# Second expert network of a two-layer model: rows that carry their gate and return address, a shared expert read from the transposed tokens, tile loop unrolled

**Trace summary.** One profiled execution on the slowest core, in us unless ns is written; L12 is line 12 of the kernel. 1 busy time (PEld: TensorE's weight loads), 2 busy tenths in 40 slices (PEclk: granted clock), 3 DMA queues, 4 the chain that ended last, 5 costly groups with the idle time before them and its releaser, 6 DMA issues. The chain is left out here.

```text
span 2618.0 us, 42777 instructions
## 1 busy us (share of the span) xinstructions
PE 1933.7 (74%) x12612; PEld 1096.8 (42%) x12613; DVE 1801.6 (69%) x2690; ACT 1232.0 (47%) x2397; POOL 1058.5 (40%) x1372
## 2 busy tenths in 40 slices
PE   3788888743279994037988999899988974989950
PEld 2466666643035552023333333333333333755530
DVE  3477777776269995459888888888888834434433
ACT  2788888841012221114666666666666652222210
POOL 2588888861723334633332332333222202700026
PEclk9889999875689997568999999999999995999985
DMA  5232323332111111154554555454544303311123
GB/s 185 87 94 92 99 92 98 95 119 92 52 29 35 34 36 42 43 175 139 177 158 139 156 163 159 130 157 144 158 139 132 114 9 102 102 45 42 43 58 95
DMA packets 273929, 265.82 MB, mean 102 GB/s; under 512 B 24873, under 2 KB 223082, under 8 KB 273514
## 3 DMA queue, kind: packets, MB, share of 16 engines
q1 hardware_dynamic: 232186, 231.44, 28.8%
q0 software_dynamic: 8192, 16.79, 2.2%
q10 hardware_dynamic: 33392, 15.61, 2.1%
HBM read 155.81 MB, written 107.96 MB: 101 GB/s over the span
## 5 line engine op out<-in xcount | busy, mean ns | idle before, releaser
L2075 ACT ACTIVATE at_prob<-at_T 128x512 f32<-128x512 f32 x1024 | 555.6, 595 | 317.3 <-PE at_T L1989 225.8
L2137 DVE TENSOR_REDUCE at_part<-at_S 128x2 f32<-128x1024 f32 x512 | 616.2, 1221 | 11.0
L372 POOL TENSOR_TENSOR all_XN<-mb_h,mb_Crep 128x1024 f32<-128x1024 f32 x128 | 301.5, 2367 | 74.5 <-DVE mb_h L569 66.7
L2061 PE MATMUL at_AC<-at_prob,a_Vg 128*32 128x512 f32 x2048 | 273.6, 606 | 0.3 <-ACT at_prob L2075 0.2
L1989 PE MATMUL at_T<-all_ident,a_slab 128*128 128x128 f32 x1408 | 224.7, 286 | 0.0
L2135 DVE TENSOR_TENSOR at_S<-at_S,a_slab 128x400 f32<-128x400 f32 (+4 forms) x320 | 153.1, 478 | 85.9 <-PE at_S L1963 67.0
L1989 PEld LDWEIGHTS at_T<-all_ident,a_slab 128*128 128x128 f32 x1408 | 148.8, 141 | 80.1 <-issue 80.1
L1435 DVE TENSOR_TENSOR e_hid<-e_B,e_sl 128x352 f32<-128x352 f32 x102 | 53.5, 524 | 181.9 <-ACT e_sl L1395 181.5
L1176 POOL TENSOR_TENSOR e_hid<-e_t,e_sl 128x512 f32<-128x512 f32 x72 | 91.1, 1265 | 193.9 <-ACT e_sl L1149 193.9
L694 PE MATMUL mb_Y<-all_ident,all_XN 128*128 128x128 f32 x1024 | 147.2, 297 | 27.3 <-POOL all_XN L372 27.1
L465 ACT ACTIVATE mb_ub<-mb_uT,mb_BT 128x256 f32<-128x256 f32 x352 | 149.2, 496 | 38.6 <-DVE mb_uT L533 38.6
(11 more groups left out here) (275 smaller groups left out, 4104.9 us busy)
## 6 DMA issues: line engine op xcount, KB each, us to landing
skew<-at_qe SPq DMA_DIRECT2D x128, 400.0 KB, 3.0
a_slab<-skew SPq DMA_DIRECT2D x128, 400.0 KB, 3.6
mb_Crep<-mamba_bc SPq DMA_DIRECT2D x128, 256.0 KB, 3.2
e_xs<-ffn_rows ACTq DMA_DIRECT2D x174, 64.0 KB, 1.8
ffn_outs<-e_o SPq DMA_DIRECT2D x174, 64.0 KB, 1.5
mb_Brep<-mamba_bc SPq DMA_DIRECT2D x40, 256.0 KB, 3.6
ffn_rows<-all_zero SPq DMA_DIRECT2D x18, 512.0 KB, 5.3
a_Q<-qk_parts SPq DMA_DIRECT2D x64, 96.0 KB
```

The lines of the kernel that those rows point to most:

```text
L372: pool.tensor_tensor(hc[:, t % NK, :, :], h[:, t % NH, :, :], Crep[:, t % NC:t % NC + 1, :].broadcast_to([P, C, W]), ALU.mult).then_inc(s[ ...
L2061: last = pe.matmul(AC[STRIP * h:STRIP * (h + 1), :], Vg[:, x // 2 % 2, kt, h, :], prob[:, (32 * x + 4 * p + h) % NPROB, :], start=(p == 0) ...
L2075: nc.scalar.activation(prob[:, g % NPROB, :], T[:, m % 3, :], ACT.Exp).then_inc(s["t_done"], 1)
L2137: dve.tensor_reduce(part[:, q % 2, half, h:h + 2], S[:, n % 2, :, :], AX, ALU.max, negate=True).then_inc(s["s_done"], 1)
```

**Old kernel.**

| what | before |
|---|---|
| time, median of 3 runs | 2619.78 us (2615.39 to 2622.47) |
| profiled execution, its own time | 2619.69 us |
| its span | 2618.0 us |
| TensorE busy over the span | 1933.7 us (74%) |
| VectorE busy | 1801.6 us (69%) |
| ScalarE busy | 1232.0 us (47%) |
| GpSimd busy | 1058.5 us (40%) |
| SyncE-issued DMA queue q1, moved | 231.44 MB |
| GpSimd's DMA queue q0, moved | 16.79 MB |

**Computes.**

```python
def _expert(x, wg, wu, wd):
    return jax.nn.silu(x @ wg) * (x @ wu) @ wd
...
shared_out = _expert(x, shared_gate, shared_up, shared_down)      # 128 -> 352 -> 128
probs = jax.nn.sigmoid(x @ Wr * routing_bias)
scores, idx = jax.lax.top_k(probs, 2)
scores = scores / scores.sum(-1, keepdims=True)
...
combined = combined + _expert(xf, routed_gate[e], routed_up[e], routed_down[e]) * weights[:, e:e + 1]
...
x = x + _L0_attn_ref(_layernorm(x, axis=-1), ...)
x = x + _L0_ffn_ref(_layernorm(x, axis=-1), ...)
x = x + _L1_attn_ref(_layernorm(x, axis=-1), ...)
x = x + _L1_ffn_ref(_layernorm(x, axis=-1), ...)
```

**Change tried.** The routed rows now have 130 values: the 128 of XN, the token's gate, and the row number in one of two result planes. They are copied into that form by GpSimd in the layer norm and scattered as before. The shared expert no longer goes through the loop: it reads XT directly, 512 tokens at a time, computes its hidden values already transposed, and adds its result to X. The 70 routed tiles follow, fully unrolled, with deeper buffers; ScalarE multiplies by the gate as it takes the result from PSUM, and GpSimd scatters each result tile to the planes by the row numbers that came with the rows. At the end the two planes are read in order with plain DMAs and added to X. The buffers' clearing at the start writes 512 or 520 byte pieces and puts spare row numbers into the empty slots.

```diff
...
                     pool.tensor_tensor(out[:, tiles(c), :], src[:, tiles(c), :], wide(mean, c),
                                        ALU.subtract).then_inc(s["centred"], 1)
+                if carry is not None:
+                    pool.wait_ge(s["centred"], NC)
+                    carry(pool, s["normed"], CT)
             @block.scalar
             def _(act):
@@ -717,20 +719,18 @@
...
-    def __init__(self, nc, room, name, T, D, E, lead):
-        self.lead, self.NT = lead, lead + (2 * T * P + E * (P - 1)) // P
+    def __init__(self, nc, room, name, T, D, E, extra):
+        self.NT, self.width = (2 * T * P + E * (P - 1)) // P, D + extra
         self.NT += self.NT % 2
...
-        self.dram = nc.dram_tensor(f"{name}_rows", (self.rows, D), F32, kind="Internal").ap()
-        self.cleared, self.fills = room.sem(f"{name}_cleared"), (self.rows - lead * P) // (8 * P)
+        self.dram = nc.dram_tensor(f"{name}_rows", (self.rows, self.width), F32, kind="Internal").ap()
+        self.cleared, self.fills = room.sem(f"{name}_cleared"), self.rows // (8 * P)
...
+class Cargo:
...
+    SPARE, EXTRA = 8 * P, 2
...
+    def __init__(self, nc, room, name, T, D):
+        self.T, self.D = T, D
+        self.rows = room.sb("cargo", [P, 2, T, D + self.EXTRA])
+        self.planes = nc.dram_tensor(f"{name}_planes", (2 * T * P + self.SPARE, D), F32, kind="Internal").ap()
+        self.copied, self.gated = room.sem("cargo_copied"), room.sem("gated")
+    def fill(self, pool, normed, XN, tiles):
+        T, D = self.T, self.D
+        pool.iota(self.rows[:, :, :, D + 1].bitcast(I32), pattern=[[T * P, 2], [P, T]], base=0,
+                  channel_multiplier=1).then_inc(self.copied, 1)
+        for c in range(T // tiles):
+            pool.wait_ge(normed, c + 1)
+            for k in range(2):
+                pool.tensor_copy(self.rows[:, k, c * tiles:(c + 1) * tiles, 0:D], XN[:, c * tiles:(c + 1) * tiles, :]
+                                 ).then_inc(self.copied, 1)
+        pool.wait_ge(self.copied, 1 + 2 * (T // tiles))
+    def put_gates(self, dve, gate):
+        dve.tensor_copy(self.rows[:, :, :, self.D], gate[:, :, :]).then_inc(self.gated, 1)
+    def scatter(self, pool, buffer, slot, sent):
+        buffer.wait(pool)
+        pool.wait_ge(self.gated, 1)
+        for t in range(self.T):
+            for k in range(2):
+                pool.indirect_dma_start(buffer.dram, bass.IndirectOffsetOnAxis(ap=slot[:, k, t:t + 1], axis=0),
+                                        self.rows[:, k, t, :], None).then_inc(sent, 16)
+        pool.wait_ge(sent, 16 * 2 * self.T)
...
+        self.loaded, self.loads, self.padded = room.sem("weights_in"), 4 + 2 * HC, room.sem("padded")
+    def pad(self, pool):
+        last = self.H - (self.HC - 1) * P
+        pool.memset(self.wd[last:, :, (self.HC - 1) * self.D:], 0.0).then_inc(self.padded, 1)
+        pool.wait_ge(self.padded, 1)
...
+    NT, T, W, UNIT = tile_expert.shape[1], X.shape[1], 512, 4
+    UNITS, NX, NXT, NO, NS, NH, STEP = T // UNIT, 8, 3, 4, 3, 3, 8
+    LEAD = UNITS * HC
...
+        xs, xT = sb("xs", [P, NX, D + cargo.EXTRA]), sb("xT", [P, NXT, P])
...
+        hid, hT = sb("hid", [P, NH, HC * P]), sb("hT", [P, NH, HC * P])
+        o, got = sb("o", [P, NO, D]), sb("got", [P, 2, 2, STEP, D])
+        G, U, HP = (room.ps(n, [P, 2, W]) for n in ("G", "U", "HP"))
+        XP, O = room.ps("XP", [P, P]), room.ps("O", [P, UNIT, D])
...
+        x_in, o_out = [sem(f"x_in{r}") for r in range(NX)], [sem(f"o_out{r}") for r in range(NO)]
+        got_in = [sem(f"got_in{r}") for r in range(2)]
...
+        def landed(eng, t):
+            eng.wait_ge(o_out[t % NO], 16 * (t // NO + 1))
...
             @block.sync
             def _(sp):
...
+                sp.wait_ge(s["sent"], 16 * 2 * T)
+                for t in range(NT):
+                    if t >= NX:
+                        landed(sp, t - NX)
+                    sp.dma_start(xs[:, t % NX, :], buffer.dram[t * P:(t + 1) * P, :]).then_inc(x_in[t % NX], 16)
+                for t in range(NT - NO, NT):
+                    landed(sp, t)
+                for c in range(T // STEP):
+                    if c >= 2:
+                        sp.wait_ge(s["second"], c - 1)
+                    for k in range(2):
+                        at = (k * T + c * STEP) * P
+                        sp.dma_start(got[:, c % 2, k, :, :], cargo.planes[at:at + STEP * P, :]
+                                     .rearrange("(t p) d -> p t d", p=P)).then_inc(got_in[c % 2], 16)
+                for c in range(T // STEP):
+                    sp.wait_ge(s["second"], c + 1)
+                    sp.dma_start(out[:, c * STEP:(c + 1) * STEP, :], X[:, c * STEP:(c + 1) * STEP, :]
+                                 ).then_inc(s["stored"], 16)
+                sp.wait_ge(s["stored"], 16 * (T // STEP))
+            @block.gpsimd
+            def _(pool):
+                cargo.scatter(pool, buffer, slot, s["sent"])
+                for t in range(NT):
+                    pool.wait_ge(s["o_ok"], t + 1)
+                    pool.indirect_dma_start(cargo.planes, bass.IndirectOffsetOnAxis(
+                        ap=xs[:, t % NX, D + 1:D + 2].bitcast(U32), axis=0), o[:, t % NO, :], None
+                        ).then_inc(o_out[t % NO], 16)
+                for t in range(NT - NO, NT):
+                    landed(pool, t)
...
             @block.tensor
             def _(pe):
                 pe.wait_ge(experts.loaded, 16 * experts.loads)
...
+                def emptied(m):
+                    if m > UNITS:
+                        pe.wait_ge(s["o_ok"], m - UNITS)
+                    elif m:
+                        pe.wait_ge(s["added"], m)
+                def shared_up(u, c):
+                    n, at = HC * u + c, slice(c * P, min((c + 1) * P, H))
+                    h = at.stop - at.start
+                    tokens = XT[:, u * W:(u + 1) * W]
+                    if n >= 2:
+                        pe.wait_ge(s["silu_ok"], n - 1)
+                    pe.matmul(G[0:h, n % 2, :], wg[:, E - 1, at], tokens, start=True, stop=True).then_inc(s["G_ok"], 1)
+                    if n >= 2:
+                        pe.wait_ge(s["h_ok"], n - 1)
+                    pe.matmul(U[0:h, n % 2, :], wu[:, E - 1, at], tokens, start=True, stop=True).then_inc(s["U_ok"], 1)
+                def shared_down(u):
+                    pe.wait_ge(s["h_ok"], HC * (u + 1))
+                    emptied(u)
...
+                        for c in range(HC):
+                            h = min(P, H - c * P)
+                            last = pe.matmul(O[:, a, :], hL[0:h, u % 2, c, a * P:(a + 1) * P],
+                                             wd[0:h, E - 1, c * D:(c + 1) * D], start=(c == 0), stop=(c == HC - 1),
+                                             skip_group_check=True)
+                    last.then_inc(s["O_ok"], 1)
+                def turn_x(t):
+                    pe.wait_ge(x_in[t % NX], 16 * (t // NX + 1))
+                    if t:
+                        pe.wait_ge(s["xT_ok"], t)
+                    pe.transpose(XP[:, :], xs[:, t % NX, 0:D], ident[:, :]).then_inc(s["x_turned"], 1)
+                def up(t, e):
+                    n = LEAD + t
+                    pe.wait_ge(s["xT_ok"], t + 1)
+                    pe.wait_ge(s["silu_ok"], n - 1)
+                    pe.matmul(G[:, n % 2, 0:H], xT[:, t % NXT, :], wg[:, ds(e, 1), :], start=True, stop=True
+                              ).then_inc(s["G_ok"], 1)
+                    pe.wait_ge(s["h_ok"], n - 1)
+                    pe.matmul(U[:, n % 2, 0:H], xT[:, t % NXT, :], wu[:, ds(e, 1), :], start=True, stop=True
+                              ).then_inc(s["U_ok"], 1)
+                def turn_h(t):
+                    pe.wait_ge(s["h_ok"], LEAD + t + 1)
+                    if t >= 2:
+                        pe.wait_ge(s["hT_ok"], t - 1)
+                    for c in range(HC):
+                        last = pe.transpose(HP[:, t % 2, c * P:(c + 1) * P], hid[:, t % NH, c * P:(c + 1) * P],
+                                            ident[:, :])
                     last.then_inc(s["h_turned"], 1)
...
+                def down(t, e):
+                    m = UNITS + t
+                    pe.wait_ge(s["hT_ok"], t + 1)
+                    emptied(m)
+                    for c in range(HC):
+                        last = pe.matmul(O[:, 0, :], hT[:, t % NH, c * P:(c + 1) * P],
+                                         wd[:, ds(e, 1), c * D:(c + 1) * D], start=(c == 0), stop=(c == HC - 1))
                     last.then_inc(s["O_ok"], 1)
...
+                def expert(t):
+                    return pe.value_load(tile_expert[0:1, t:t + 1], min_val=0, max_val=E - 2)
+                for u in range(UNITS):
+                    for c in range(HC):
+                        shared_up(u, c)
+                    if u:
+                        shared_down(u - 1)
+                shared_down(UNITS - 1)
```

(203 more changed lines are left out.)

38 lines of the change are left out of this document (3 added, 35 removed).

**After the run.** Faster: a run takes 4.6% less time than it did.

The changed kernel takes 2499.48 us (median of 4 runs, 2497.79 to 2500.35) beside 2621.12 us (median of 4) of the kernel before on the same chip: ratio 0.9537, 95% interval 0.9519 to 0.9556, so 121.6 us less. The profiled execution has a span of 2498.2 us (before: 2618.0).

A forecast was written before the change was run, and what follows sets the result against it. TensorE was taken to bound the routed tiles: starting near 2303 us, 207 us of them end near 2510, and a 33 us tail ends the span near 2543. Forecast 2545 us, between 2528 and 2578.

The forecast's parts named there:

- The ending: Combine after the loop: gathers go, plane reads and stores remain, 33 us, 59 less than before.
- The routed tiles: 70 tiles in the loop stay bound by TensorE: 2.95 us each, 207 us, ending near 2510 us.
- The shared tiles: In the loop, 32 tiles of 3.06 us, 98 us, become eight units of 11 us, 88 us in all.
- the routed part begins near 2303 us: Routed tiles wait for 64 scatters, 81 us plus landing and first load, ending together with the shared units.
- The row copies in the layer norm: Copies at the end of the layer norm, said to give back perhaps 1 us.
- The feared long way round of the unrolled tiles: Expert reads or late scatters hold TensorE 1.2 us a tile: routed part 290 us, kernel about 2627 us.
- Rows of 520 bytes: Case where these rows cost GpSimd twice as much, bringing the kernel only to about 2595 us.

**Why the prediction was wrong.**

The direction was right, the time was not: 2545 us forecast, between 2528 and 2578, and 2499.48 us measured. Two causes, of nearly equal weight, make the gain of 121.6 us: the ending is 63 us shorter, and the 70 routed tiles take about 55 us less. Only the first was in the forecast in full.

**The ending, near the forecast.** The prediction said that the 64 gathers after the loop become scatters hidden in the loop, and that the ending falls from 92 to 33 us. It fell from 91.8 to 28.4 us. With the old ending put back in the changed kernel, the time is 2561.5 us, 62 us more, and the routed tiles keep their pace (2.28 us each beside 2.29 with the scatters). That 33 came so near is in part luck: it was chosen below a sum of twelve transfers of 3.4 us, but the plane reads landed in 5.5 us and the stores in 6.0 us, and more of them ran at once than was thought.

**The routed tiles, the step that failed.** The prediction said that "the 70 routed tiles stay bound by TensorE" and that only the loop's issue, about 0.2 us a tile, could go, and put them at 2.95 us a tile (0.2 off its 3.06 is 2.86; that slip is 6 us in all). They take 2.29 us. Before, they took 3.07, so 70 tiles gave about 55 us where 8 were forecast. The mistake was to read TensorE's busy share, 109.9 of 120 us, as a bound. In those 120 us its weight loads were busy for only 68.1 us, and a product's busy time grew when its own weights came late (0.85 us instead of 0.76 for 352 columns); after, TensorE is busy for 120.0 us, its weight loads for 95.1, and 34% more tiles pass. The Trainium skill says this on the page Perfetto Trace Analysis, in Identifying the Most-Contended Engine: matmul busy time is no good measure of the distance to the limit, and the busy share of weight loads is one of two to use instead. The trace agrees, with 57% before and 79% after. The load for the second up product begins 0.41 us after that for the first in the kernel after, while the first product still runs, and 0.89 us after it in the kernel before. The Trainium skill states on the page TensorE: Matmul & The Clock Gate, in Step-by-step: what each phase is for, that TensorE can pull a weight load ahead of products still running. The kernel after agrees, with these 0.41 us.

What delayed the weights was shown by taking the delays out of the kernel before, one after another:

| kernel before, with ... | time, us | ratio | us a routed tile |
|---|---|---|---|
| nothing changed | 2619.5 and 2624.36 | 1 | 3.07 |
| TensorE's routed loop unrolled | 2599.6 | 0.9923 | 2.79 |
| and one read of the expert number per tile | 2594.27 | 0.9897 | 2.72 |
| and SiLU ahead of the next tile's row copy on ScalarE | 2584.29 | 0.9857 | 2.58 |
| and the row loads issued by SyncE, not ScalarE | 2563.22 | 0.9777 | 2.29 |

The last line has the pace of the changed kernel, with the old ending, two buffers of each kind and the old order of products. Unrolling is worth about 20 us and the second read of an expert number about 5 us. More, about 30 us, came from ScalarE: its program put a 0.34 us DMA issue and the copy of the next tile's rows ahead of a SiLU that could have run, so VectorE's hidden copies and the rows of the next tile reached TensorE late. The two reductions add up: 1 - 0.9777 of 2620 us is 58 us for the loop, the ending gives 62 us, and the sum of 120 us is the measured gain but for 2 us; two smaller changes nearly cancel, 7 us less in the shared tiles' stretch and 5 us more ahead of it. Each line's share holds in this order; the second read of the expert number, put back alone in the changed kernel, cost 10.7 us there.

**The shared tiles.** The prediction gave the 32 tiles of the shared expert 3.06 us each, 98 us, and eight units of 512 tokens, 11 us each, in their place. The average hid two things. Before, a shared tile took 2.54 us (276 matmul records from 2235 to 2285 us), as in these lines of the loop's first product. And the loop then stood still until the scatters had landed (TensorE was idle for 3.2 us), with three shared tiles to go; the last line is the first routed tile:

```profile
2240.49 0.76 PE L1325 MATMUL e_A<-f_wg,e_xT 128*128 128x352 f32 x2
...
2242.94 0.76 PE L1325 MATMUL e_A<-f_wg,e_xT 128*128 128x352 f32 x2
...
2245.58 0.76 PE L1325 MATMUL e_A<-f_wg,e_xT 128*128 128x352 f32 x2
...
2297.28 1.54 PE L1325 MATMUL e_A<-f_wg,e_xT 128*128 128x352 f32 x2 [3.19 <-ACT e_xT L1391]
...
2307.05 0.85 PE L1325 MATMUL e_A<-f_wg,e_xT 128*128 x2 [0.20 <-issue]
```

and the first routed tile of the kernel after:

```profile
2305.10 1.54 PE L1429 MATMUL e_G<-f_wg,e_xT 128*128 x2 [0.44 <-ACT e_xT L1492]
```

The eight units were mis-sized too: they took 67.0 us (2218.30 to 2285.29), 7.8 us each in the steady part, where 88 were forecast. That does not show in the time, because 64 scatters of 1.26 us end this stretch: TensorE waits 18.0 us for the first rows. So the forecast that the routed part begins near 2303 us held (2303.28) for the scatters' reason alone, and with some luck. From the first row scatter to the first routed product it was 92.7 us and is 85.7 us. That the first products after such a pause take longer (1.54 us) goes with a lower granted clock: 0.50 from 2296 to 2308 us in the kernel after, the lower of its two levels, behind the 18.0 us of idle time.

The same lines were in the trace at hand and would have shown that tiles which read no expert number ran at 2.54 us in the old loop, with two buffers of each kind. Even that was no floor: with SiLU first and the row loads on SyncE, shared tiles in the old loop ran at 2.26 us (279 records from 2240 to 2285 us). Why the unrolled routed tiles with one read took 2.72 us and not 2.54 under ScalarE's old order was not tested.

**Smaller points.** The row copies in the layer norm were said to give back about 1 us; from the end of attention to the first row scatter it took 75.2 us and takes 76.3. What was not forecast is the buffers' clearing at the start: SyncE's issue of its 18 stores takes 25.5 us instead of 20.9 and ends at 41.7 us instead of 37.2, and in both kernels the next stage starts 0.9 us behind it. That fits the 4 us by which the attention ends later: its last steps began at 2135.8 to 2140.5 us in the five profiles with the old clearing, and at 2141.8 to 2148.9 us in the three with the new one. The feared long way round of the unrolled tiles did not come: a result scatter lands 2.2 us after its issue. The row loads did wait for the scatters, as they reuse their buffers (61 waits), but eight tiles ahead, and TensorE waited for no row load but the first. Rows of 520 bytes cost GpSimd 959 ns a scatter, as rows of 512 did. Twice that would have added 64 x 0.96 = 61 us, so the 2595 us that the prediction gave for it should have been about 2605.

**What to carry to other kernels.**

Before a stage is called bound by TensorE, look at its weight-load row: if loads start only when the product before has ended, the busy share is not a floor (here 92% busy left room for 34% more tiles). Look for what comes just ahead on the engines that feed it, above all for a DMA issue or a copy for the next tile that stands in program order ahead of work which is ready. And take the pace from a stretch in which one kind of tile runs, not from the average over the loop.

**What was not expected of the hardware.**

A DMA issue of 0.34 us on ScalarE's queue, once a tile and 0.4 us ahead of a copy that TensorE waits for, cost about 0.29 us a tile: moving it to SyncE brought 2.58 down to 2.29 us. A 352-column up product shows 0.85 us busy when its weights come late and 0.76 us when they come early, at the same granted clock of 1.00, so part of the busy time that the profile shows for a product can be waiting.
